# Position products side by side, and unrouted rows as one affine step on GpSimd

## The diff under test

On TensorE the position products of both banks now stand together, ahead of the second key product. On VectorE the copy of the position products stands after the first of three patch subtractions; the second follows the copy, and the third stands between the two parts of the routing. The unrouted rows move from VectorE, where they were `xf * p + resid`, to GpSimd, where two factors per row are formed first and each tile is then one `resid * (1 + c0 * p) + c1 * p`, with `c0`, `c1` the layer norm's scale and shift. There they stand ahead of the subtraction of the row maximum.

```diff
+        kept = buf("kept", [P, 3, TPG])
...
                 for e in range(DC + 1):
                     query_key(i, e)
                 position_scores(i, 0)
+                position_scores(i, 1)
                 query_key(i, DC + 1)
-                position_scores(i, 1)
                 query_key(i, DC + 2)
                 query_key(i, DC + 3)
...
-            def unrouted(g):
-
-                dve.wait_ge(s["gate_p"], g + 1)
-                dve.wait_ge(s["h2_stored"], 16 * g + 16)
-                for t in range(TPG):
-                    dve.scalar_tensor_tensor(out=resid[:, t, :], in0=xf[:, t, 0:D], scalar=xf[:, t, D:D + 1],
-                                             in1=resid[:, t, :], op0=ALU.mult, op1=ALU.add).then_inc(s["outd_ready"], 1)
-
...
                 piece_peak(i)
                 if not last:
-                    for t in range(TPG):
-                        patches_lo(i + 1, t)
+                    patches_lo(i + 1, 0)
                 position_scores(i)
+                if not last:
+                    patches_lo(i + 1, 1)
                 if not first:
                     gate_logits(i - 1)
+                if not last:
+                    patches_lo(i + 1, 2)
+                if not first:
                     gate_choice(i - 1)
                 scores_max(i)
-                if not first:
-                    unrouted(i - 1)
                 probabilities(i)
                 turn_probs(i)
...
             gate_choice(GROUPS - 1)
-            unrouted(GROUPS - 1)
...
+            def unrouted(g):
+
+                hold_until(pool, [(s["gate_p"], g + 1), (s["h2_stored"], 16 * g + 16)], pool_passed)
+                pool.tensor_tensor(kept[:, 0, :], coef2[:, 0, :], xf[:, :, D], ALU.mult).then_inc(s["kept_work"], 1)
+                pool.tensor_tensor(kept[:, 2, :], coef2[:, 1, :], xf[:, :, D], ALU.mult).then_inc(s["kept_work"], 1)
+                hold_until(pool, [(s["kept_work"], 3 * g + 2)], pool_passed)
+                pool.tensor_scalar(kept[:, 1, :], kept[:, 0, :], 1.0, None, ALU.add).then_inc(s["kept_work"], 1)
+                hold_until(pool, [(s["kept_work"], 3 * g + 3)], pool_passed)
+                for t in range(TPG):
+                    pool.tensor_scalar(resid[:, t, :], resid[:, t, :], kept[:, 1, t:t + 1], kept[:, 2, t:t + 1],
+                                       ALU.mult, ALU.add).then_inc(s["outd_ready"], 1)
+
...
                 if not first:
                     coefficients2(i - 1)
+                    unrouted(i - 1)
                 centre(i)
                 residual(i)
                 spreads(i)
...
             coefficients2(GROUPS - 1)
+            unrouted(GROUPS - 1)
```

More of the change, by code:

```diff
@@ L385, in tower @@
             coef2_work coef2_ready xf_ready gate_mm logits_added logits_read gate_maxed gate_centred
-            gate_exped gate_summed gate_p cand_a cand_b outd_ready spread_work gate_scaled logits_scaled piece_in piece_peaked expert_peaked expert_peaks_mm""".split()
+            gate_exped gate_summed gate_p cand_a cand_b outd_ready spread_work gate_scaled logits_scaled kept_work piece_in piece_peaked expert_peaked expert_peaks_mm""".split()
         s = {n: sem(n) for n in names}
```

## The computation

```python
# attention runs over the 32 images, 8 heads, separately for each of 576 positions
AC = jnp.einsum('ibnd,jbnd->ijbn', q_h + r_w_bias, k_h)
BD = _rel_shift(jnp.einsum('ibnd,jnd->ijbn', q_h + r_r_bias, r_k))
attn_prob = jax.nn.softmax((AC + BD) * scale, axis=1)
...
# the expert layer: xf is the layer norm of h
out = jnp.where(keep[:, None], gathered, xf) * route_probs[:, None]
...
h = h + out
```

## Where the time went without the edit

| what | value |
|---|---|
| median of three runs | 3346.47 us (3346.09 to 3348.28) |
| the profiled execution: its own time | 3341.48 us |
| the profiled execution: span | 3339.7 us |
| TensorE busy (matmul) | 3167.0 us, 95% |
| VectorE busy | 2127.2 us, 64% |
| ScalarE busy | 1260.5 us, 38% |
| GpSimd busy | 924.3 us, 28% |
| granted TensorE clock, 100 to 2650 us | 1.00 |
| TensorE busy in the 2550 us from 100 to 2650 us | 2487.62 us |

### Its profile

How to read it: one execution, slowest core, us unless ns; L and a number is a source line. 1 busy time by engine, 2 the same in 40 slices (tenths; PEclk the granted TensorE clock), 3 DMA queues, 4 the chain that set the end, 5 groups by cost and what they waited for, 6 DMA issues and landing times. The chain is left out here.

```text
span 3339.7 us, 76401 instructions
## 1 busy us (share of the span) xinstructions
PE 3167.0 (95%) x29568; PEld 1985.3 (59%) x29568; DVE 2127.2 (64%) x3522; ACT 1260.5 (38%) x2043; POOL 924.3 (28%) x1590
## 2 busy tenths in 40 slices
PE   4999999999999999999999999999999958999998
PEld 4666666666666666666666666666666545555554
DVE  4465665656565656566665656565656586777776
ACT  2434344343434343434334343434343444222221
POOL 1121212111121212121211112121212134676776
PEclk9999999999999999999999999999999979999999
DMA  4122231313132222223131313222222205248222
GB/s 157 58 84 99 78 103 65 103 65 103 65 103 71 97 83 85 96 81 103 66 103 65 103 65 103 70 98 78 90 91 85 73 32 178 62 135 276 75 61 66
DMA packets 148616, 306.80 MB, mean 92 GB/s; under 512 B 37628, under 2 KB 38396, under 8 KB 146144
## 3 DMA queue, kind: packets, MB, share of 16 engines
q1 hardware_dynamic: 109152, 253.68, 22.7%
q0 software_dynamic: 39424, 52.57, 5.0%
HBM read 213.45 MB, written 178.96 MB: 117 GB/s over the span
## 5 line engine op out<-in xcount | busy, mean ns | idle before, releaser
L411 PE MATMUL turn_ps<-wT_hi,qkv_hi_sb 128*128 128x384 f16 x1536 | 503.1, 328 | 3.7 <-DVE wT_lo L725 1.2
L412 PE MATMUL turn_ps<-wT_lo,qkv_hi_sb 128*128 128x384 f16 x1536 | 502.0, 327 | 0.0
L413 PE MATMUL turn_ps<-wT_hi,qkv_lo_sb 128*128 128x384 f16 x1536 | 501.7, 327 | 0.0
L706 DVE TENSOR_TENSOR x_lo<-x_raw_sb,x_hi 128x768 fp32r<-128x768 f32 x144 | 137.9, 958 | 488.2 <-ACT x_hi L588 488.2
L926 POOL TENSOR_TENSOR scores<-scores,row_max 128x768 f32<-128x768 f32 x48 | 91.8, 1913 | 1135.4 <-DVE row_max L790 1135.4
L411 PE MATMUL wide_ps<-tok_hi_sb,x_hi 128*128 128x512 f32 x864 | 356.6, 413 | 10.9 <-DVE x_lo L706 10.4
L412 PE MATMUL wide_ps<-tok_lo_sb,x_hi 128*128 128x512 f32 x864 | 342.1, 396 | 0.0
L413 PE MATMUL wide_ps<-tok_hi_sb,x_lo 128*128 128x512 f32 x864 | 342.1, 396 | 0.0
L609 ACT ACTIVATE kT_sb<-turn_ps,qkv_b_sb,down_sb 64x384 f32<-64x384 f32 x384 | 255.9, 667 | 122.7 <-PE turn_ps L413 120.1
L1322 PE MATMUL prod<-w_hi_sb,xT_hi 128*128 128x512 f16 x704 | 267.1, 379 | 0.2 <-DVE xT_lo L1274 0.2
L1323 PE MATMUL prod<-w_lo_sb,xT_hi 128*128 128x512 f16 x704 | 267.1, 379 | 0.0
(11 more groups left out here) (215 smaller groups left out, 6166.7 us busy)
## 6 DMA issues: line engine op xcount, KB each, us to landing
x_raw_sb<-in_patches SPq DMA_DIRECT2D x144, 384.0 KB, 5.9
token_rows<-xf_sb SPq DMA_DIRECT2D x48, 774.0 KB, 7.9
token_rows<-resid_sb SPq DMA_DIRECT2D x48, 768.0 KB, 3.7
out_rows<-resid_sb SPq DMA_DIRECT2D x48, 768.0 KB, 4.4
shift_scratch<-bd SPq DMA_DIRECT2D x48, 384.0 KB, 2.4
bd<-shift_scratch SPq DMA_DIRECT2D x192, 96.0 KB, 2.2
piece<-in_expert_pieces SPq DMA_DIRECT2D x48, 341.5 KB, 3.2
w_raw_sb<-in_expert_wT SPq DMA_DIRECT2D x16, 1024.0 KB, 6.4
```

What stands on the lines that cost most here:

```text
L411: pe.matmul(out, a_hi, b_hi, start=first, stop=False)
L412: pe.matmul(out, a_hi, b_lo, start=False, stop=False)
L413: return pe.matmul(out, a_lo, b_hi, start=False, stop=last)
L706: dve.tensor_sub(x_lo[:, t, :], x_raw[:, t, :], x_hi[:, t, :].bitcast(F32)).then_inc(s["x_los"], 1)
```

## Measured

Faster: a run takes 2.2% less time than it did.

The changed kernel takes 3271.14 us (median of four runs, 3270.31 to 3272.4) against 3346.28 us for the kernel before (also four runs): a ratio of 0.9776, 95% interval 0.9759 to 0.9793. That is 75 us less, 1.6 us for each of 47 group steps.

What follows compares the result with a forecast made beforehand. The prediction took TensorE to set the pace of the 48 groups, with one listed wait. Taking 1.2 us off each of 47 groups, 56 us, and nothing after them, it gave 3290 us, 8 in 10 between 3277 and 3314 us.

Steps and rivals of the forecast that it cites:

- That the wait was the thing to remove: TensorE's only listed wait from 1000 to 2500 us, ahead of the product of values and turned probabilities: 1.27 us per group.
- the early copy: VectorE's position copy ahead of two patch subtractions: shift back about 5 us sooner, score sum about 2 us earlier.
- The size per group: Gain taken in the group loop: 1.2 us for each of 47 groups, 56 us, and nothing after the groups.
- That moving the unrouted rows helps by some 0.3 us: Three unrouted rows, 3.30 us, leave VectorE for GpSimd; their end had held the row sums by some 0.3 us.
- The fear of GpSimd working beside VectorE: GpSimd's residual beside VectorE's normalising and transposes may lengthen them; no size given.
- The prediction's other way: GpSimd's affine rows at half pace, maximum subtraction about 1 us later, TensorE's wait 0.8 us longer: about 3384 us; slower 0.07.

## Looking back

### Why the direction was right and the range too high

**The main cause.** TensorE waited 1.34 us in every group for the transposed probabilities, and the copy of the position products, which starts the chain to them, stood behind two patch subtractions that nothing in that chain needs. With VectorE's new order alone put into the kernel before, the time fell from 3344.8 to 3281.53 us and the wait was gone: 63 of the 75 us. The rest is TensorE's own work: with that order in place and the two position products put together as well, and the unrouted rows still on VectorE, the time fell by another 11 us, to 3270.31 us, which is the changed kernel's time. With the products put apart again in the changed kernel it took 3285.21 us in place of 3271.14, 14 us more, without any wait.

**That the wait was the thing to remove: right.** The prediction took TensorE for the pace-setter, its only wait for the one ahead of the product with the values, and the early copy for what ends it. It put the copy about 5 us and the score sum about 2 us sooner. Counted from the first query matmul of a group (1009.03 us before, 1033.87 after), the copy's end came 5.19 us sooner (18.08 to 12.89) and the score sum 2.45 us (24.13 to 21.68), released by the content product, as was said; 0.29 us of the 2.45 are the content product itself coming sooner. The prediction also had both position products ready for the early copy. That was not needed: with the new order alone the copy still waited 1.75 us for the second product, and TensorE's wait was gone all the same.

**The size per group: the step that failed.** The prediction summed the whole gain as "1.2 us for each of 47 groups, 56 us", all of it from TensorE's wait. The group step became 1.58 us shorter (54.37 to 52.79), 75 us in all. Two parts make the 19 us that are missing. The wait was 1.34 us from start to start, where the listed 1.27 us counts from a modelled end, and all of it went: 47 x 1.34 = 63 us, 7 more than the term. And the prediction had no term for TensorE itself, though the diff reorders its work: two position products in a row save one entry and one exit of that kind of matmul, 0.24 to 0.3 us per group, 11 to 14 us by the two pairs of runs that differ in this alone. On the trace the stage from the first query matmul to the first value matmul, position products included, went from 17.51 to 17.22 us. With the whole wait and no such term the sum is 3346 - 63 = 3283 us, still inside the range of 3277 to 3314 us; with the term it is 3346 - 47 x (1.34 + 0.24 to 0.3), 3269 to 3272 us. So the missing term is what put the measured 3271 us below the range.

**What the trace says of that switch.** Key matmuls use weights of 128 columns and position matmuls weights of 32. The starts of neighbouring key matmuls lie 0.16 us apart, those of the last key matmul and the first position matmul 0.25 us. The type changes there too, from f16 to f32, but that is not what costs it: into the gate's products, f16 on both sides and again from 128 columns to 32, it is 0.31 us in the kernel before where the matmuls ahead stand 0.22 us apart, the same 0.09 us more. From the last key matmul to the first value matmul, both of 128 columns, it is 0.17 us. The Trainium skill, in "TensorEngine Tiling (Array Packing)", section Key Properties, says that changing the tiling mode, as against changing only the tile, drains TensorE; the 0.25 us and the 0.31 us agree with that, though no run here shows that a drain is what fills them.

**That moving the unrouted rows helps by some 0.3 us: no gain here.** With the rows put back on VectorE in the changed kernel it took 3270.31 us, the same. Alone, on the kernel before, the move was worth 27 us, since there the chain was late: the listed wait fell from 1.27 to 0.61 us. The two gains overlap: with the copy early and the rows on VectorE the transposes end 0.94 us before TensorE comes for them, with the rows on GpSimd 1.40 us, and what the move adds is not used.

**The fear of GpSimd working beside VectorE: it did not come.** The prediction's other way was that the affine rows run at half pace and delay the subtraction of the maximum. They took 2.27 us for three, beside VectorE's score sum and its row maximum, exactly as long as GpSimd's other affine rows; the subtraction began 0.27 us after the maximum was ready. The transposes took 3.97 us beside GpSimd's residual, and the row sums 0.95 us, as before (3.97 and 0.94).

### What to carry to other kernels

Where one engine is full and has one wait, follow the wait's chain back to its first link and look for work that stands ahead of that link on its engine without belonging to it: here, moving it behind cost nothing and gave 63 us. When a change also reorders the full engine's own work, give that a term of its own in the sum, however small per pass; 0.24 to 0.3 us of 53 was about a sixth of this gain. And a piece of a change can be worth something alone and nothing in company, as the moved rows were (27 us and none), or do harm alone: the two position products together cost 34 us alone, since the chain that TensorE waits for then started later, and gave 11 to 14 us once the wait was gone.

### What the runs showed of the hardware

Before, GpSimd's subtraction of the row maximum ran beside VectorE's unrouted rows, each with two inputs in SBUF, and both paid. The subtraction took a median of 1.92 us there and 1.48 us in the changed kernel, where no VectorE instruction runs beside it; the three rows took 3.30 us there and 2.08 us after the last group, with nothing beside them. The three rows of one group of the kernel before (shortest, median and longest in ns):

```profile
L768 DVE SCALAR_TENSOR_TENSOR resid_sb<-xf_sb,resid_sb x3: 743/745/1978, 1036.1 to 1038.7; 128x512 f32<-128x512 f32 x3
```

The extra time falls on one row alone, the second: it starts at 1036.78, during the subtraction (1036.28 to 1038.21), and ends 0.55 us after it. The first and third take what a row takes alone. The Trainium skill, in "GPSIMD Engine Reference", section Specifications, says that GpSimd shares its SBUF interfaces with VectorE and contends with VectorE's instructions that have two SBUF inputs; the trace agrees, by these times. VectorE's transposes, which have one input, kept their 3.97 us beside GpSimd's affine rows.
